# Recommender tower on eight cores: the first two tiles spread by matrix products, and half of a plain f32 block split into rounded parts

### What does this kernel compute?

```python
e = stack([tbl_f[ids[:, f]] for f in range(32)], axis=1)      # B x 32 x 64
hidden = e
for i, (w, b) in enumerate(((w0, b0), (w1, b1))):              # 128 outputs each
    z = einsum('bhd,bfd->bhfd', hidden, e).reshape(B, -1, 64)
    y = relu(einsum('bcd,oc->bod', z, w) + b[None, :, None])
    if i == 0:
        hidden, direct = y[:, :64], y[:, 64:]
    else:
        direct = y
    finals.append(direct)
z = concatenate(finals, axis=1).sum(-1)                        # B x 192
h = concatenate([z, dense_ctx], axis=1)                        # B x 208
h = maximum(h @ W_top1 + b_top1, 0)
h = maximum(h @ W_top2 + b_top2, 0)
return h @ W_top3
```

### What does the change do?

Layer 0 of two tiles ahead, a halved block, and the order of the gathers.

- Tiles 0 and 1: the gathered rows go from SBUF to SBUF (`xin`); ScalarE rounds them, VectorE subtracts, and TensorE spreads the high and low rows over the partitions with matrices of zeros and ones. VectorE makes the layer-0 products from PSUM, and ScalarE keeps the spread rows as the first half of `xrot`. Only the second half of `xrot` is loaded for these tiles. Layer 0 of tiles 0 and 1 stands ahead of the loop.
- Of the four plain f32 blocks of layer 1, two stay plain. The other two are split: the product goes to PSUM (`zc`), ScalarE rounds it (`zch`), VectorE subtracts (`zcl`), and TensorE makes three rounded products of each.
- GpSimd issues 21 gathers first, and 1, 2, 2, 2, 2, 2 in tiles 0 to 5.

```diff
+PAIR = UNIT // 2
 PLAIN = (0, 0)
+SHORT = (0, PAIR)
 SPLIT = ((0, UNIT), (1, 0), (1, UNIT))
 NSPLIT = len(SPLIT)
+HALVED = PAIR + NSPLIT * UNIT
...
+SPREAD = 2
+SPREAD_STEP = 2 * FIELDS
+SELECT = RIGHTS * (GROUPS - 1) + FIELDS + HALF
+SPREADS = 2 + UNIT
...
-EARLY_GATHERS = 12
+EARLY_GATHERS = 21
+LATE_GATHERS = (1, 2, 2, 2, 2, 2)
...
+        xin = zp[:, 0, :]
+        select_in = zp[:, 1, 0:SELECT]
+        xs = zl[:, 2, 0, :]
+        select = zl[:, 2, :, :].rearrange("p j n -> p (j n)")[:, N:N + SPREADS * P].rearrange("p (k m) -> p k m", k=SPREADS)
...
+        zc = topA[:, LEFTS:LEFTS + PAIR, :]
+        spread_to = ((topA[:, 0:PAIR, :], topA[:, PAIR:2 * PAIR, :]), (y1[:, :, :], topA[:, PAIR:2 * PAIR, :]))
+        spread_alone_to = (y1[:, 0, :], other[:, :])
...
+        def load_fields(eng, t, g):
+            first = SPREAD_STEP * t + HALF * g
+            eng.dma_start(xin[first:first + HALF, :], rows[:, t, g, :]).then_inc(xin_in[t], 16)
...
+            for n in range(EARLY_GATHERS):
+                gather(n)
             for t in range(TILES):
+                late = EARLY_GATHERS + sum(LATE_GATHERS[:t])
+                late = range(late, late + sum(LATE_GATHERS[t:t + 1]))
                 if t in SET_AT:
                     products_set(SET_AT.index(t))
                 low1(0, t)
-                if t + EARLY_GATHERS < TILES:
-                    gather(t + EARLY_GATHERS, 0)
+                for n in late[0:1]:
+                    gather(n)
                 if t in SET_AT:
                     low_set(SET_AT.index(t))
                 if t < LAST:
                     low1(1, t)
-                if t + EARLY_GATHERS < TILES:
-                    gather(t + EARLY_GATHERS, 1)
+                for n in late[1:2]:
...
             sp.wait_ge(gathered[0], 16 * GATHERS)
+            load_fields(sp, 0, 0)
...
+            for g in range(GATHERS):
+                load_fields(sp, 1, g)
...
-            load_other(sp, 0, LOWER)
-            load_start(sp, 0, LOWER)
-            load_start(sp, 1, LOWER)
-            load_alone(sp, 0)
-            load_x(sp, 0, [1], LOWER)
+            load_x(sp, 0, [1])
+            sp.dma_start(w1s[:, PAIR + UNIT:, :], w1_blocks[:, 2 * PAIR + UNIT:, :]).then_inc(w1_in[1], 16)
             sp.wait_ge(x_written[1], 32)
-            load_alone(sp, 1)
-            load_other(sp, 1)
-            load_x(sp, 1, [0])
+            load_x(sp, 1, [1])
+            sp.dma_start(w0_st, w0_stacks).then_inc(w0_stack_in, 16)
...
+            sp.wait_ge(z0_made, 2)
+            sp.wait_ge(alone_made, 1)
             load_other(sp, 2)
+            load_x(sp, 2, [0])
...
+            def round_short(t):
+                act.wait_ge(short_made, t + 1)
+                at_least(act, short_high_done, t)
+                nc.scalar.activation(zch[:], zc, ACT.Copy).then_inc(short_high, 1)
+            def keep_left(t):
+                act.wait_ge(left_spread, t + 1)
+                nc.scalar.activation(xoth[:, t, :], other[:], ACT.Copy).then_inc(left_kept, 1)
+            def keep_rights(t, h):
+                act.wait_ge(z0_made, 2 * t + h + 1)
+                nc.scalar.activation(xrot[:, t, PAIR * h:PAIR * (h + 1), :], spread_to[t][h],
+                                     ACT.Copy).then_inc(rights_kept, 1)
+            def round_x(t):
+                act.wait_ge(xin_in[t], 16 * GATHERS)
+                mine = slice(SPREAD_STEP * t, SPREAD_STEP * t + FIELDS)
+                nc.scalar.activation(xs[mine, :], xin[mine, :], ACT.Copy).then_inc(x_high, 1)
...
+            act.dma_start(select_in, selection).then_inc(select_loaded, 16)
             act.dma_start(w0_ab, w0_pairs).then_inc(w0_in, 16)
+            act.wait_ge(select_loaded, 16)
+            for k, n, offset, step in ((UNIT + 1, 1, 0, LEFT0_STEP), (0, UNIT, 0, RIGHTS), (UNIT, 1, HALF, RIGHTS)):
+                nc.scalar.activation(select[:, k:k + n, :], view(select_in, offset, [[1, n], [step, GROUPS], [1, FIELDS]]),
+                                     ACT.Copy).then_inc(select_ready, 1)
             act.wait_ge(gathered[0], 16 * GATHERS)
+            load_fields(act, 0, 1)
             write_x(act, 0, 1)
-            act.dma_start(w0_st, w0_stacks).then_inc(w0_stack_in, 16)
-            act.dma_start(w1p[:], w1_blocks[:, 0, :, :]).then_inc(w1p_in, 16)
-            act.dma_start(w1s[:, 0, :, :], w1_blocks[:, 1, :, :]).then_inc(w1_in[0], 16)
+            act.dma_start(w1s[:, 0:PAIR + UNIT, :], w1_blocks[:, PAIR:2 * PAIR + UNIT, :]).then_inc(w1_in[0], 16)
+            act.dma_start(w1p[:], w1_blocks[:, 0:PAIR, :]).then_inc(w1p_in, 16)
             act.dma_start(cols[:], columns).then_inc(cols_in, 16)
-            act.wait_ge(x_written[0], 32)
-            load_other(act, 0, UPPER)
-            load_start(act, 0, UPPER)
-            load_start(act, 1, UPPER)
-            load_x(act, 0, [1], UPPER)
-            act.dma_start(w1s[:, 1:, :, :], w1_blocks[:, 2:, :, :]).then_inc(w1_in[1], 16)
-            round_weights(slice(0, 1))
-            act.wait_ge(stack_folded, 1)
-            nc.scalar.activation(wp[0:STACK, :, :], w0[0:STACK, KIND_STACK:KINDS, :], ACT.Copy).then_inc(wp_high, 1)
-            place_other(0)
+            round_x(0)
+            keep_left(0)
+            round_x(1)
+            keep_rights(0, 0)
+            round_weights(slice(0, PAIR + UNIT))
+            keep_rights(0, 1)
+            keep_left(1)
+            keep_rights(1, 0)
+            round_weights(slice(PAIR + UNIT, HALVED))
             act.wait_ge(cols_in, 16)
             hidden_out(0, 0)
+            keep_rights(1, 1)
             hidden_out(0, 1)
             direct_out(0)
-            round_weights(slice(1, NSPLIT))
             for t in range(TILES):
...
+                round_short(t)
                 round1(1, t)
...
+            def low_x(t):
+                dve.wait_ge(x_high, t + 1)
+                mine = slice(SPREAD_STEP * t, SPREAD_STEP * t + FIELDS)
+                out = slice(mine.stop, mine.stop + FIELDS)
+                nc.vector.tensor_tensor(xs[out, :], xin[mine, :], xs[mine, :].bitcast(F32),
+                                        ALU.subtract).then_inc(x_low, 1)
+            def products_spread(t, h):
+                dve.wait_ge(left_kept, t + 1)
+                dve.wait_ge(rights_spread, 2 * t + h + 1)
+                mine = slice(PAIR * h, PAIR * (h + 1))
+                to = z[:, 1, mine, :] if t else z0[:, mine, :]
+                nc.vector.tensor_tensor(to, view(xoth[:, t, :], 0, [[0, PAIR], [1, N]]), spread_to[t][h],
+                                        ALU.mult).then_inc(z0_made, 1)
             def products_alone(t):
-                dve.wait_ge(alone_in[t], 32)
-                mine = slice(FIELDS * t, FIELDS * (t + 1))
-                nc.vector.tensor_tensor(za[mine, 0, :], xlow[mine, :], xhigh[mine, :], ALU.mult).then_inc(alone_made, 1)
-            def products0(t, halves=range(2)):
+                dve.wait_ge(left_kept, t + 1)
+                dve.wait_ge(alone_spread, t + 1)
+                nc.vector.tensor_tensor(za[FIELDS * t:FIELDS * (t + 1), 0, :], xoth[0:FIELDS, t, :],
+                                        spread_alone_to[t][0:FIELDS, :], ALU.mult).then_inc(alone_made, 1)
...
+            def products_short(t):
+                hidden, x = operands(SHORT, t, PAIR)
+                if t == 0:
+                    dve.wait_ge(rights_kept, 2 * SPREAD)
+                nc.vector.tensor_tensor(zc, hidden, x, ALU.mult).then_inc(short_made, 1)
+            def low_short(t):
+                dve.wait_ge(short_high, t + 1)
+                at_least(dve, short_low_done, t)
+                nc.vector.tensor_tensor(zcl[:], zc, zch[:].bitcast(F32), ALU.subtract).then_inc(short_low, 1)
...
-            for half in range(2):
-                products0(0, [half])
+            low_x(0)
+            products_spread(0, 0)
+            low_x(1)
+            products_spread(0, 1)
             products_alone(0)
-            low_weights(slice(0, 1))
-            low_stack()
-            products_plain(0, 2)
-            products1(0, 0)
-            low_weights(slice(1, NSPLIT))
+            low_weights(slice(0, PAIR + UNIT))
+            for h in range(2):
+                products_spread(1, h)
             products_alone(1)
-            sum_direct(0)
-            products0(1)
-            products1(1, 0)
-            dve.wait_ge(w1_low, 2)
-            products1(2, 0)
-            for t in range(1, TILES):
-                if t + 1 < TILES:
+            low_weights(slice(PAIR + UNIT, HALVED))
+            for t in range(TILES):
+                if t and t + 1 < TILES:
                     products0(t + 1)
-                sum_direct(t)
-                products1(0, t)
-                if t > 1:
-                    sum_last(t - 2)
-                products_plain(t, 1)
+                if t:
+                    sum_direct(t)
+                if t == 0:
+                    products_plain(t)
+                    products1(0, t)
```

(188 more changed lines are left out.)

100 lines of the change are left out of this document (42 added, 58 removed).

### What does the profiler show before the change?

The page is one execution under the profiler, slowest core; times in us unless marked ns, Lnnn a source line. Parts: engine busy times, 40 slices in busy tenths (PEclk is TensorE's granted clock), DMA queues, the critical chain, the costliest instruction groups (busy, mean ns, idle before and its releaser), DMA issues.

```text
span 303.0 us, 2863 instructions; the slowest of 8 cores (294.5 to 303.0 us)
## 1 busy us (share of the span) xinstructions
PE 261.5 (86%) x888; PEld 166.1 (55%) x888; DVE 208.9 (69%) x126; ACT 188.6 (62%) x204; POOL 248.2 (82%) x88
## 2 busy tenths in 40 slices
PE   0000969859999999999999999999999999999995
PEld 0000324525748474848484847485757575757683
DVE  0001379098878678696969697978879796939461
ACT  1010093936877494959595969686877777676503
POOL 5777307959999999999999999999898979797500
PEclk9999969979999999999999999999999999999999
DMA  3899999995794999969693956999969790000000
GB/s 102 160 229 202 210 220 219 190 216 131 164 207 71 231 232 241 223 135 229 132 225 69 220 111 145 223 229 232 195 117 213 150 234 30 0 0 0 2 0 0
DMA packets 22784, 46.52 MB, mean 154 GB/s; under 512 B 13393, under 2 KB 13922, under 8 KB 18802
## 3 DMA queue, kind: packets, MB, share of 16 engines
q1 hardware_dynamic: 20226, 42.08, 64.7%
q10 hardware_dynamic: 1520, 3.22, 4.8%
q0 software_dynamic: 1024, 1.05, 1.8%
HBM read 43.06 MB, written 2.10 MB: 149 GB/s over the span
## 4 chain that ended last, share of the span: by engine, by line
PE 64%; POOL 13%; issue 11%; DMA 7%; DVE 2%; ACT 1%; SPq 1%; POOLq 0%; ACTq 0%
PE y L703 22%; PE y L674 15%; PE y L696 14%; PE y L709 12%; POOL zl L278 9%; DMA xrot<-x_rows 4%; POOL rows L269 3%; DMA rows<-in_table,table_rows 2%; PE y L688 1%; DVE z L601 1%; ACT zh L465 1%; DMA id_base<-in_ids 1%; ACT topA L448 0%; SPq L253 0%; POOL za L285 0%
## 5 line engine op out<-in xcount | busy, mean ns | idle before, releaser
L278 POOL TENSOR_TENSOR zl<-z,zh 128x2048 fp32r<-128x2048 f32 x46 | 210.1, 4593 | 26.0 <-ACT zh L465 18.7
L465 ACT ACTIVATE zh<-z 128x2048 fp32r<-128x2048 f32 x48 | 91.7, 1913 | 54.1 <-DVE z L601 51.2
L601 DVE TENSOR_TENSOR z<-topA,xrot 128x2048 f32<-128x2048 f32 x48 | 108.2, 2277 | 3.8 <-POOL zl L278 3.8
L674 PE MATMUL y<-z,w 128*128 128x512 f32 x128 | 62.0, 630 | 34.9 <-DVE z L570 30.4
L703 PE MATMUL y<-zh,w1h 128*128 128x512 f32 x192 | 75.2, 392 | 0.0
L703 PE MATMUL y<-zh,w1l 128*128 128x512 f32 x192 | 74.9, 390 | 0.0
L448 ACT ACTIVATE topA<-y,cols 32x512 f32<-32x512 f32 (+1 forms) x96 | 62.2, 648 | 13.1 <-PE y L682 9.3
L696 PE MATMUL y<-zp,w1p 128*128 128x512 f32 x128 | 60.6, 618 | 2.8 <-DVE zp L594 2.8
L674 PEld LDWEIGHTS y<-z,w 128*128 128x128 f32 x128 | 25.7, 203 | 62.1 <-issue 61.1
L709 PE MATMUL y<-zl,w1h 128*128 128x512 f32 x192 | 57.9, 424 | 0.1
L570 DVE TENSOR_TENSOR z<-other,xrot 128x2048 f32<-128x2048 f32 (+1 forms) x17 | 36.7, 2160 | 30.0 <-DMA xrot<-x_rows 15.2
(11 more groups left out here) (39 smaller groups left out, 52.1 us busy)
## 6 DMA issues: line engine op xcount, KB each, us to landing
xrot<-x_rows SPq DMA_DIRECT2D x122, 256.0 KB, 7.7
xoth<-x_rows SPq DMA_DIRECT2D x62, 64.0 KB, 7.0
x_rows<-rows SPq DMA_DIRECT2D x31, 64.0 KB, 8.8
zps<-zqh SPq DMA_DIRECT2D x12, 64.0 KB, 8.6
z<-in_w ACTq DMA_DIRECT2D x1, 640.0 KB, 4.3
xlow<-x_rows SPq DMA_DIRECT2D x10, 64.0 KB, 3.1
xhigh<-x_rows SPq DMA_DIRECT2D x10, 64.0 KB, 3.7
rows<-in_table,table_rows POOLq DMA_INDIRECT x32, 8.0
```

The source lines that it names most:

```text
L278: nc.gpsimd.tensor_tensor(zl[:, i, :, :], z[:, i, :, :], zh[:, i, :, :].bitcast(F32), ALU.subtract).then_inc(z_low[i], 1)
L465: nc.scalar.activation(zh[:, i, :, :], z[:, i, :, :], ACT.Copy).then_inc(z_high[i], 1)
L601: nc.vector.tensor_tensor(z[:, i, :, :], hidden, x, ALU.mult).then_inc(z_made[i], 1)
L674: nc.tensor.matmul(y0[:], w0[:, j, :], z0[:, j, :], start=(j == 0), stop=False)
```

### How long did it take before?

| what | before |
|---|---|
| time, median of 3 | 304.95 us (304.42 to 305.19) |
| span of the profiled execution, slowest core | 303.0 us |
| spans of the eight cores | 294.5 to 303.0 us |
| TensorE products, busy | 261.5 us (86%) |
| GpSimd, busy | 248.2 us (82%) |
| VectorE, busy | 208.9 us (69%) |
| ScalarE, busy | 188.6 us (62%) |
| DMA engines' busy share, 0 to 35 us / 35 to 60 us / 100 to 150 us | 0.88 / 0.98 / 0.95 |
| GpSimd's subtraction of a block of four, mean | 4,593 ns |
| first product on TensorE starts at | 30.39 us |

### What did the forecast say?

Loads and GpSimd were taken to bound the start, TensorE the rest before, and VectorE with ScalarE the loop after. Sum: 304.95 - 16 (start) + 3 (gathers) + 8.5 (loop) = 300.5 us, range 294 to 307 us.

### Did it help?

Change in run time: +3.9%.

The kernel after takes 315.08 us (median of 5 executions, 313.58 to 316.73) against 304.71 us before on the same chip (median of 5): slower by 10.4 us, a ratio of 1.034. From two of the five executions there is also a ratio of 1.0393 on record, with a 95% interval of 1.0305 to 1.048.

What follows compares the result with a forecast made beforehand.

Steps and rivals of the forecast that it cites:

- TensorE's saving: Loop, layer 1: two f32 blocks become six rounded products on TensorE, whose tile falls from 15.31 to 14.96 us.
- The loop's price: Tiles 4 to 15: three half-size VectorE instructions add 1.4 us to the turn with ScalarE; some 8.5 us lost.
- The start: Tiles 0 and 1: spreading from SBUF brings GpSimd's first subtraction 14 us earlier, near 32 us; lead about 16 us by tile 1.
- late gathers: After the start: gathers that GpSimd issues later cost it some 3 us of the lead.
- The rival: Late loads leave the start 8 us gained, a 16.4 us turn loses 13 us: about 310 us; slower given 0.21.

### Why was the prediction wrong?

The main cause of the outcome is the halved block. With it alone, on the kernel before, the time was 314.72 us against 303.82 us, and this 10.9 us is as much as the whole change lost (10.4 us). Its three instructions of 1.21, 1.22 and 1.21 us replace one of 2.28 us in the turn that VectorE and ScalarE take around `left` (layer 0's result in PSUM, which layer 1's products read), and the turn goes from 14.67 to 15.88 us a tile, past the 15.31 us that TensorE had needed. The loop cost about 11 us, and of the 13 us that the new start was to give back, 2.2 us were left at tile 4 on the last core.

Point by point:

- **TensorE's saving.** It was predicted that fewer TensorE cycles (15.31 to 14.96 us a tile) would not be seen, since VectorE and ScalarE take over as the limit. Right: TensorE, busy for every one of 50 us from 150 to 200 us before, now waits 1.8 us of them on core 0.
- **The loop's price.** Predicted was a tile of about 16.05 us and 8.5 us lost over tiles 4 to 15 (12 x 0.74 would be 8.9). The tile is 15.88 us, and the loss from tile 4 on is about 11 us on core 7 (195.7 against 184.8 us). The mechanism was right and the term somewhat small. The forecast reckoned with 15.31 us for all twelve tiles of before. But counted from one first subtraction on GpSimd to the next, the tiles before had run at 13.7 us at first and at 14.7 us on the mean, faster than TensorE's, and the first subtraction of the last tile stood 23.2 us before the end. After, the mean is 15.7 us and the rest 22.6 to 24.2 us: 11 x (15.73 - 14.68) = 11.5 us from tile 4 to tile 15, less 0.5 us in the rest on core 7.
- **The start: the step that failed.** Predicted were a first subtraction on GpSimd 14 us earlier, 16 us won by tile 1 and 3 us lost to late gathers, 13 us in all. The last of the eight cores had its first subtraction at 46.0 us before (core 7) and at 41.7 us after (core 0): 4.3 us. At tile 4 it was 118.2 against 116.0 us: 2.2 us. The 46.0 us that the forecast started from was the latest core; cores 0 to 3 had stood at 36.5 to 40.8 us before, and the change brought them next to nothing or made them later (40.4 to 41.7 us). So 11 of the 14.6 us by which the forecast (300.5 us) missed lie here, and the rest in the loop and between the executions. What the later gathers cost by themselves no run shows.
- **What was missed there, first: the held sum.** The prediction had no term for VectorE's small instructions on the weights, which it so put at nothing. A sum of two halves of weights, 0.42 us before, took 9.35 us on core 7 and up to 11.0 us on others, as it met GpSimd's subtractions. Tile 1 followed tile 0 by 23.3 us, against 21.8 us before. With this sum and a second small instruction, a subtraction of 32 x 256, moved to GpSimd that became 16.7 us, tile 4 began at 110.9 us on the last core instead of 116.0, and the kernel took 306.74 us instead of 315.08. So the experiment shows that 5 of the 11 us missing at tile 4, and 7 to 8 us of the time, hung on these two instructions, though before they are under 1 us of work.
- **Missed, second: the late cores.** The best core had its first subtraction at 31.4 us, as forecast (32 us). But the four cores of one die had it only at 40.4 to 41.7 us, because VectorE's last layer-0 product of tile 1 started 6.7 to 8.6 us after TensorE's record of the rows that it needs. The kernel with the spreading alone had the same on the same four cores (first subtraction at 41.0 to 44.2 us), and it still gained 5.4 us. It isn't bound to the four: with the two sums on GpSimd only cores 1 and 3 were late (43.0 and 41.5 us), and cores 0 and 2 had their first subtraction at 34.5 to 35.4 us. What delays these cores stays open, and with it the rest of the missing 11 us: no kernel was run to tell it.
- **The rival.** It had been named that the start might gain only 8 us and that the turn might take 16.4 us, for 310 us. Its direction was the outcome; the start was worse than that and the turn better. Its reason for the start, loads that come late, is not what the slowest core shows: on core 2 no load stands in the chain of waits from 12 to 74 us. On core 7 loads do stand in it until 40.71 us, ahead of the held sum.

How one could have known: the sum's operands are all in SBUF, GpSimd's subtractions are too, and the diff moves the one under the other. The Trainium skill, "SBUF — State Buffer", section "Who interferes with whom", says that a VectorE instruction with two SBUF inputs contends with a GpSimd instruction that reads SBUF, while one with at most one SBUF input, outside the 2-port modes, does not. The Trainium skill, same page, section "Summary: rules for kernel authors", adds that whoever issues second is blocked until the first is done. The trace agrees in that the sum with both inputs in SBUF took 9.35 us instead of 0.42, and that VectorE's products with one operand in PSUM kept their 2.27 to 2.29 us beside the same subtractions. It differs in the length: the sum began during a subtraction that ended at 44.60 us, and ended only at 50.58 us, after two more GpSimd instructions. On cores 0 to 3 the sum's record even begins 0.4 us before that of the subtraction (47.01 against 47.41 us on core 0), and it was held all the same. The measurement decides.

### What carries over to other kernels?

Before a block is moved from a full engine to others, work out the turn of those others, with the waits between them: here VectorE was 69% busy, yet its turn with ScalarE had only 0.64 us to spare under TensorE's 15.31 us, and the block added 1.2 us. A gain at the start is worth what the slowest core keeps of it after the next tiles, so follow it to the point where the steady loop begins. When work is moved in time, look at what runs on GpSimd at the new place: a small VectorE instruction with both inputs in SBUF can cost as much as a run of GpSimd's instructions (here 0.42 us became 9.35 to 11.0).

### What did the hardware show that was not expected?

- A VectorE sum of 128 x 256 with all operands in SBUF took 0.42 us while GpSimd gathered, 1.97 us when it began in one subtraction with a gather behind it, and on six cores 9.35 to 11.0 us where GpSimd had three instructions in a row; on the two other cores it got in between them and took 2.80 us. A subtraction of 32 x 256 took 4.82 us beside another of GpSimd's.
- GpSimd's own subtractions were not longer for it: 4.62 and 4.48 us while VectorE was held, 4.57 to 4.62 us elsewhere.
- On the four cores of one die, VectorE's last layer-0 product of tile 1 started 6.7 to 8.6 us after TensorE's recorded end of the work that it needed; on the cores of the other die, 0.1 us after it. With the two sums on GpSimd two cores of that die had 9.2 and 11.0 us and the two others 0.1 us. Why is open: it wasn't tried.
